# Squares of the first layer: one float32 matmul in the first five blocks, earlier in the step in the later ones

**Profiler page.** One profiled execution on the slowest core, in us unless ns is written; L12 is line 12 of the kernel. 1 busy time (PEld: TensorE's weight loads), 2 busy tenths in 40 slices (PEclk: granted clock), 3 DMA queues, 4 the chain that ended last, 5 costly groups with the idle time before them and its releaser, 6 DMA issues.

```text
span 236.1 us, 4153 instructions
## 1 busy us (share of the span) xinstructions
PE 206.6 (88%) x1488; PEld 152.7 (65%) x1488; DVE 173.3 (73%) x250; ACT 155.4 (66%) x327; POOL 139.9 (59%) x132
## 2 busy tenths in 40 slices
PE   0753894898988899999899899999998999999996
PEld 0231551555554577878677678787877787878995
DVE  4497996378989889898998778989878789731000
ACT  2514746486868778797887877878787868736103
POOL 3777778777777777777787777777776000000000
PEclk9975897699999999999999999999999999999999
DMA  4751695100000100010000010100000000000000
GB/s 121 155 202 14 177 386 154 11 11 13 4 10 7 12 8 9 6 16 6 9 8 10 6 12 6 12 7 10 7 8 7 0 0 3 0 0 4 0 3 0
DMA packets 9305, 8.47 MB, mean 36 GB/s; under 512 B 5507, under 2 KB 8195, under 8 KB 9156
## 3 DMA queue, kind: packets, MB, share of 16 engines
q1 hardware_dynamic: 4760, 6.64, 9.1%
q0 software_dynamic: 4096, 1.06, 4.9%
q10 hardware_dynamic: 428, 0.50, 0.8%
HBM read 7.85 MB, written 0.01 MB: 33 GB/s over the span
## 4 chain that ended last, share of the span: by engine, by line
PE 57%; DVE 5%; ACT 4%; issue 3%; DVEq 0%; ACTq 0%
PE top_ps L902 9%; PE sums_ps L877 7%; PE h_ps L845 7%; PE h_ps L852 6%; PE h_ps L846 6%; PE h_ps L1049 4%; PE outer_ps L829 3%; PE top_ps L928 2%; PE turn_ps L868 2%; PE top_ps L915 1%; PE top_ps L920 1%; ACT products_hi L550 1%; PE turn_ps L807 1%; DVE stack L415 1%; PE h_ps L840 1%
## 5 line engine op out<-in xcount | busy, mean ns | idle before, releaser
L324 POOL DMA_INDIRECT emb<-table,rows_sb x128 | 139.7, 1091 | 42.0 <-issue 38.7
L444 DVE TENSOR_TENSOR products_lo<-products,products_hi 128x1024 fp32r<-128x1024 f32 (+1 forms) x54 | 53.2, 1006 | 19.5 <-ACT products_hi L550 16.6
L550 ACT ACTIVATE products_hi<-products 128x1024 fp32r<-128x1024 f32 (+1 forms) x54 | 46.5, 880 | 14.7 <-issue 9.3
L845 PE MATMUL h_ps<-products_hi,w_hi 128*128 128x512 f32 x86 | 41.9, 487 | 0.0
L432 DVE TENSOR_TENSOR products<-outer_ps,kept 128x1024 f32<-128x1024 f32 x32 | 38.8, 1211 | 2.6 <-ACT kept L550 1.9
L550 ACT ACTIVATE sums<-sums_ps 128x320 f32<-128x320 f32 x61 | 26.6, 437 | 12.3 <-PE sums_ps L877 11.3
L846 PE MATMUL h_ps<-products_hi,w_lo 128*128 128x512 f32 x86 | 34.3, 399 | 0.0
L902 PE MATMUL top_ps<-sums,w_sb 128*128 128x128 f32 x234 | 31.4, 279 | 0.5 <-issue 0.5
L902 PEld LDWEIGHTS top_ps<-sums,w_sb 128*128 128x128 f32 x234 | 29.4, 192 | 2.4 <-issue 1.2
L852 PE MATMUL h_ps<-products_lo,w_hi 128*128 128x512 f32 x86 | 26.0, 405 | 0.0
L877 PE MATMUL sums_ps<-diag,h1t 64*128 64x160 f32 x248 | 25.2, 322 | 0.0
(11 more groups left out here) (109 smaller groups left out, 285.9 us busy)
## 6 DMA issues: line engine op xcount, KB each, us to landing
w_sb<-w SPq DMA_DIRECT2D x1, 2496.0 KB, 12.0
emb<-table,rows_sb POOLq DMA_INDIRECT x128
wtop_sb<-wtop SPq DMA_DIRECT2D x2, 512.0 KB
parts<-hot_sb SPq DMA_DIRECT2D x45, 7.0 KB, 1.8
hot_all<-rows_dram SPq DMA_DIRECT2D x1, 672.0 KB
sums<-hot_table ACTq DMA_DIRECT2D x1, 464.0 KB, 3.9
sums<-w_ab SPq DMA_DIRECT2D x1, 448.0 KB, 5.3
sums<-w_ba SPq DMA_DIRECT2D x1, 448.0 KB, 6.3
```

What stands on the lines that cost most here:

```text
L324: nc.gpsimd.indirect_dma_start(emb[k][:, j, :], None, table, bass.IndirectOffsetOnAxis(ap=rows_sb[:, n, j:j + 1], axis=0),).then_inc(gathe ...
L444: nc.vector.tensor_tensor(products_lo[h][:, tiles, :], products[h][:, tiles, :], products_hi[h][:, tiles, :].bitcast(F32), ALU.subtract).t ...
L550: return nc.scalar.activation(out_, in_, ACT.Copy)
L845: nc.tensor.matmul(h1_ps[:], w0_hi[:, w, :], hi, start=(w == 0 and not exact), stop=False)
```

**Starting point.**

| what | value |
|---|---|
| median of 3 runs | 237.09 us (236.38 to 237.78) |
| the profiled execution: its time, its span | 237.91 us, 236.1 us |
| PE busy | 206.6 us, 88% of the span |
| DVE, ACT busy | 173.3 us (73%), 155.4 us (66%) |
| POOL (gathers) busy | 139.9 us (59%), to 182.1 us |
| PE waits, all: for w0 or w1 at L840 | 3.5 us, 1 time |
| PE waits, all: for h_sb at L868 | 4.3 us, 3 times |
| PE waits, all: for top_sb at L937 | 1.0 us, 2 times |
| DVE, one split of the squares (L451) | 0.75 us |

**Computes.**

```python
e = stack([tbl_f[ids[:, f]] for f in range(39)], axis=1)      # [512, 39, 16]
h1 = einsum('bfd,bqd,hfq->bhd', e, e, W0)                     # h = 128
h2 = einsum('bfd,bqd,hfq->bhd', e, h1, W1)
z = concatenate([h1, h2], axis=1).sum(axis=2)                 # [512, 256]
u = relu(concatenate([z, dense_ctx], axis=1) @ W_top1 + b_top1)   # 512
u = relu(u @ W_top2 + b_top2)                                     # 256
y = u @ W_top3
```

**Modification.** For blocks 0 to 4 (`EXACT_BLOCKS`) the squares are multiplied in float32 with weights masked to one row of each field (`w0_squares`), with no split on DVE and no second activation on ACT. For the later blocks the split of the squares follows directly on the low parts, and the matmul of the squares moves from the end of the step to the middle. ACT's copy of h, DVE's split and the order of ACT's copies move with it. The second layer's 13 fields of a step are one piece at the step's end instead of three (6, 2 and 5). The last matmul of the top network and the copy of y go to the next step. The waits for `w1` and for the top network's weights go from before step 1 to the first use. The idle-time matmuls (`keep_warm`) of the first steps wait for, and write, something else.

```diff
 def split_squares(n):                                   # DVE
+    if n < EXACT_BLOCKS:
+        return
-    dve.wait_ge(squares_ready, 2 * (n + 1))
+    dve.wait_ge(squares_ready, 2 * (n + 1) - EXACT_BLOCKS)
...
 def step(n, k, more=2):                                 # DVE
     take_lo(n, 1, False)
+    split_squares(n)
     if more:
         multiply(n + 1, k + 1, 0, False)
-    split_squares(n)
-    if more:
         take_lo(n + 1, 0, False)
...
+nc.vector.tensor_scalar(w0_squares[:], w0_ab_sb[:, TILES, :],
+                        masks_sb[:, PER_TILE + 2:PER_TILE + 3], None, ALU.mult)
...
 def step(...):                                          # ACT
     square(n, k, False)
-    take_h1t(n - 1)
     if first:
         take_second(n + 1, k + 1)
+    take_h1t(n - 1)
+    if c and k % CHUNK_BLOCKS == 1:
+        keep_y(c - 1)
     take_hi(n, 1, False)
+    square_hi(n, k, False)                              # nothing for n < EXACT_BLOCKS
     if mlp:
         keep_top1(c, 0)
     if more:
         keep_outer(n + 1, k + 1, 0, False)
         keep_middle(n + 1, k + 1, False)
-    keep_sums(n - 1, k - 1, sums_c, [0])
-    square_hi(n, k, False)
-    keep_sums(n - 1, k - 1, sums_c, [1])
+    keep_sums(n - 1, k - 1, sums_c, [0, 1])
     if mlp:
         keep_top1(c, 1)
     if more:
         take_hi(n + 1, 0, False, [0])
+    keep_h1(n, False)
...
-    keep_h1(n, False)
-    if mlp:
-        keep_y(c)
...
-act.wait_ge(top_loaded, 5 * DMAS_IN)
 for n in range(EARLY, BLOCKS):
+    if n == DENSE_STEP:
+        act.wait_ge(top_loaded, 5 * DMAS_IN)
...
 def layer_squares(n):                                   # TensorE
+    if n < EXACT_BLOCKS:
+        pe.wait_ge(squares_ready, n + 1)
+        nc.tensor.matmul(h1_ps[:], w0_squares[:], squares[:],
+                         start=False, stop=True).then_inc(h1_done, 1)
+    else:
+        pe.wait_ge(squares_split, n + 1 - EXACT_BLOCKS)
+        nc.tensor.matmul(h1_ps[:], w0_hi[:, TILES, :], squares_hl[:],
+                         start=False, stop=True).then_inc(h1_done, 1)
...
 def step(n, k, half, c, last=False):                    # TensorE
     if first:
         layer_hi(n, 0, False)
-    else:
-        place_outer(n, k, 1, False)
     if mlp:
         top1(c, 0)
-    some_z2(0)
     turn(n - 1, n + 1)
+    if c and phase == 1:
+        top3(c - 1)
...
         if phase == 0:
             layer_hi(n, 1, False)
             if mlp:
                 top1(c, 1)
             layer_lo(n, 1)
+            layer_squares(n)
             for c_, u in LOOKED_UP.get(n, ()):
                 look_up(c_, u)
-            some_z2(1)
-        else:
-            if not last:
-                place_rows(n + 1, k + 1)
-            if mlp:
-                for m in range(M2):
-                    top2(c, m)
-            some_z2(2)
     sum_over_d(n - 1, k - 1, between)
-    layer_squares(n)
-    if n <= CHUNK_BLOCKS:
-        pe.wait_ge(product_ready, 4 * (n + 1))
-        keep_warm(5, outer_ps[:, 2, :])
-    if mlp:
-        top3(c)
+    if not last:
+        place_rows(n + 1, k + 1)
+        place_outer(n + 1, k + 1, 1, False)
+    if n < CHUNK_BLOCKS:
+        pe.wait_ge(sums_ready, SUMS * (n - 1) + 3)
+        keep_warm(5, sums_ps[:, 0, :])
+    if mlp:
+        for m in range(M2):
+            top2(c, m)
+    elif c is not None:
+        z2(c, range((phase - 1) * FIELDS // 3, phase * FIELDS // 3))
...
-pe.wait_ge(w1_loaded, DMAS_IN)
-pe.wait_ge(top_loaded, 5 * DMAS_IN)
```

More of the change, by code:

```diff
@@ L59 @@
 TOP1_HALVES = (range(0, M1 // 2), range(M1 // 2, M1))
-Z2_CUTS = (0, 6, 8, FIELDS // 3)
 EARLY = 1
@@ L143, in dlrm_cin_tower @@
         products_lo = [sb(f"products_lo{i}", [P, PER_HALF, COLS], F32R) for i in range(2)]
+        w0_squares = sb("w0_squares", [P, H], F32)
         squares = sb("squares", [P, COLS], F32)
@@ L147, in dlrm_cin_tower @@
         h1t = sb("h1t", [P, GROUPS, H], F32)
-        masks_sb = sb("masks_sb", [P, PER_TILE + 2], F32)
+        masks_sb = sb("masks_sb", [P, PER_TILE + 3], F32)
         diag = [sb(f"diag{i}", [P, PER_TILE, GROUPS * SLOTS], F32) for i in range(2)]
@@ L529, in _ @@
             dve.wait_ge(select_loaded, 3 * DMAS_IN)
+            nc.vector.tensor_scalar(w0_squares[:], w0_ab_sb[:, TILES, :], masks_sb[:, PER_TILE + 2:PER_TILE + 3], None,
+                                    ALU.mult).then_inc(w0_step, 1)
             nc.vector.scalar_tensor_tensor(w0_hi[:, TILES, :], w0_hi[:, TILES, :].bitcast(F32),
@@ L586, in square @@
             def square(n, k, first):
-                if not first:
-                    act.wait_ge(squares_split, n)
+                if 0 < n <= EXACT_BLOCKS:
+                    act.wait_ge(h1_done, n)
+                elif n:
+                    act.wait_ge(squares_split, n - EXACT_BLOCKS)
                 nc.scalar.activation(squares[:], kept[k % 2][:, 0, :], ACT.Square) \
@@ L594, in square_hi @@
             def square_hi(n, k, first):
-                if not first:
-                    act.wait_ge(h1_done, n)
+                if n < EXACT_BLOCKS:
+                    return
+                act.wait_ge(h1_done, n)
                 nc.scalar.activation(squares_hl[:], kept[k % 2][:, 0, :], ACT.Square) \
@@ L856, in layer_squares @@
             def layer_squares(n):
-                pe.wait_ge(squares_split, n + 1)
-                nc.tensor.matmul(h1_ps[:], w0_hi[:, TILES, :], squares_hl[:],
-                                 start=False, stop=True).then_inc(h1_done, 1)
+                if n < EXACT_BLOCKS:
+                    pe.wait_ge(squares_ready, n + 1)
[5 more added lines that the diff above has]
+                                     start=False, stop=True).then_inc(h1_done, 1)
             def turn(n, rows):
@@ L897, in z2 @@
                 if fields[0] == 0:
+                    if c == 0:
+                        pe.wait_ge(w1_loaded, DMAS_IN)
                     pe.wait_ge(sums_ready, SUMS * CHUNK_BLOCKS * (c + 1))
@@ L908, in top1 @@
                 if half == 0:
+                    if c == 0:
+                        pe.wait_ge(top_loaded, 5 * DMAS_IN)
                     pe.wait_ge(z2_ready, c + 1)
@@ L968, in step @@
                     pe.wait_ge(dense_split, 2)
[L970 to L974, removed]
                 first = n == EARLY
@@ L1081, in _ @@
             keep_warm(6, sums_ps[:, 0, :])
-            pe.wait_ge(w0_step, 4)
+            pe.wait_ge(w0_step, 5)
             pe.wait_ge(ident_loaded, DMAS_IN)
@@ L1196 @@
     assert len(done) == PAIRS
-    masks = np.zeros((P, PER_TILE + 2), np.float32)
+    masks = np.zeros((P, PER_TILE + 3), np.float32)
     for r in range(P):
@@ L1203 @@
         masks[r, PER_TILE + 1] = -1.0 if kind == "weights_lo" else 0.0
+        masks[r, PER_TILE + 2] = 1.0 if kind == "hi" else 0.0
     id_data = np.stack([ids, size, last, first_row], axis=1)
```

**Outcome.** The kernel now needs 1.6% more time.

The changed kernel takes 241.08 us (240.55 to 242.58, 4 runs) against 237.44 us (236.38 to 238.68, 4 runs) of the kernel before: a ratio of 1.0162, 95% interval 1.0093 to 1.0230. It is slower, by 3.6 us between the medians and 3.8 us by the ratio; the interval lies above 1 as a whole. A ratio in this document is formed from the single runs with its interval, and it need not equal the quotient of the medians.

The account below looks back on a forecast made before the run. The prediction took GpSimd's gathers to cap gains up to step 13 and TensorE to be nearly full from step 5. Gains of 1.5 us at the front, 11 x 0.3 and 0.7, about 5 us, gave 232.0 us, range 229.0 to 235.5.

Parts of the forecast that it names:

- The wait for the second layer's weights ahead of step 1: Before step 1, TensorE waits 3.48 us for weights not needed until step 5; the change was to remove this wait.
- Only about 1.5 us of it stays: At the front, in the first steps: gathered rows land no earlier, so the gain there was put at 1.5 us.
- Closing the first layer in mid-step and copying h there: At the head of the first blocks' steps: most of TensorE's wait for copied h goes, counted as 4 x 1.4 us.
- The strongest way to the other side: TensorE meets the squares' split: 0.3 us new wait in 11 steps, front's gain lost, about 239 us; slower had chance 0.07.
- The float32 matmul fits into the time that is freed: First five blocks: well under 1 us of matmul added to each fits freed time; DVE is spared a 0.75 us split.
- The second layer in one piece gives about 0.3 us a step: From step 5, TensorE nearly full: one piece, fewer switches and no wait at top3 give about 0.3 us in 11 steps.
- No wait ahead of the top network's last matmul: At top3, which waits for top2's copy: 1.0 us by the rows, entered in the sum as 0.7 us.
- The gathers cap the gain up to the last block: Up to step 13, rows landing 2.07 us after last issue cap gains: about 1 us first, at most 7 at the end.

**Why the prediction was wrong.**

I forecast 232.0 us and measured 241.08: the sign was wrong. **The main cause is the new order of ACT's, DVE's and TensorE's work around the squares and the copy of h: put alone into the kernel before, it made it 1.33% slower (interval 0.77 to 1.89%; 240.83 against 236.75 us). The second layer in one piece, alone, cost 0.77% (0.45 to 1.09%; 239.41 against 237.11 us).** Taken the other way round it agrees: with the second layer put back into three pieces, the changed kernel, which kept the new order, was still 1.34% slower than the one before. The two parts sum to 2.10%, which the intervals do not separate from the 1.62% of the whole change.

- *The wait for the second layer's weights ahead of step 1, 3.48 us, goes away.* It did, and step 1 began 4.2 us earlier. *Only about 1.5 us of it stays, since the gathered rows come no earlier.* The mechanism was right, the size was not: TensorE waited 3.56 us for block 2 in step 1 instead, and the weights' waits moved alone gave 0.2 us, nothing that can be told from noise (236.73 against 236.91 us).
- *Closing the first layer in mid-step and copying h there takes away most of the wait at the turn*, the place where TensorE transposes h. This step failed. The wait for h did go (4.3 us in three waits to none), but the turn also waits for `diag`, the spread rows, and the wait for h was only the one that ended last. In step 3 of the kernel before, `diag` ended at 77.17 and the copy of h at 77.66, so half a microsecond was all that could be had, where I had counted 1.4 us in each of four steps (5.6 us, more than the table's 4.3). `diag` ends a chain on ACT: rounding, copy of the sums, first part of the next rows, second part, `diag`. The change put the copy of h (0.58 us) into that chain, ahead of the sums' copy, and with split squares also the 0.75 us split ahead of DVE's products. With the new order alone the `diag` of step 3 came 1.2 us later in the step, and the turn 0.8 us later; steps 2 to 4 lost 1.9 us. I subtracted the wait that the profile named and did not redo the sum with the next one behind it.
- *The strongest way to the other side was 0.3 us of new wait in each of 11 steps, as TensorE meets the split of the squares right behind the low parts.* The time it gave, 239 us, is near the measured one, but that is luck: no wait of TensorE for the split squares is among those of the changed kernel. With the new order alone, the loss from step 5 on lay mostly (1.8 us) in the three stretches into the top network's steps, where TensorE waited 0.72, 0.37 and 0.37 us for the second layer's copied result ahead of the top network's first matmul.
- *The float32 matmul fits into the time that is freed, and DVE is spared 0.75 us a block.* Half right: with the float32 squares alone nothing changed (236.77 against 236.75 us), so at the old place the spared DVE time was not on the path. At the new place it was: with the squares split there, steps 2 and 3 took 0.8 us longer (25.12 against 24.32 us).
- *The second layer in one piece gives about 0.3 us a step, by fewer switches and since TensorE is full.* This failed too. A fuller TensorE does not make the piece's place free. Six of the thirteen fields had stood in the gap ahead of the turn, where TensorE waits for others. Moved behind the turn, they left it idle for 2.59 us at the end of step 4. In this execution the granted clock fell afterwards: 0.65 of full speed over 4.9 us, so partly at the lower level, 1.2 GHz, and a matmul of 512 columns took 0.63 instead of 0.39 us. The Trainium skill, "TensorE: Matmul & The Clock Gate", section "What's actually happening", says that the gate knows two levels and that activity opens it. The trace agrees on the levels, with 0.50 from 89.5 to 92.5 us and 1.00 from 93 us on, and the clock rose while TensorE was busy. The dip's price is shown: the stretch from the turn of step 5 to that of step 6 took 12.48 us with it, and 10.92 us without it, in the changed kernel with its squares split. Its cause is not: that run had a hole of 2.73 us in the same place and kept 1.00. With idle-time matmuls in the hole, and with six fields put back in step 5 alone, the clock stayed at 1.00 too and steps 4 to 7 were 1.24 and 1.28 us shorter, about the price of the dip, but neither kernel's time against the one before was clearly lower (1.76% and 1.45% over it, against 1.62%).
- *No wait ahead of the top network's last matmul, 0.7 us.* That wait went (1.0 us to none), but 1.2 us of waits for the second layer's copied result stand ahead of the top network's first matmul instead. No run took this move alone.
- *The gathers cap the gain up to the last block.* Right in kind, wrong in size. I took the 2.07 us from the end of a gather to the landing from the first gather of block 3 instead of the last of block 2, whose issue ended at 36.83, so its rows landed 3.9 us later, while the weights were being loaded. By the same slip I took the first gather of block 4 for the last of block 3, which ended at 48.08. Later, with little other traffic, ACT's waits for blocks 3 and 4 ended 1.45 and 1.33 us behind the last issue, in the kernel before with the second layer in one piece. By that block 3 had some 1.7 us of slack (an estimate from 51.20 - 48.08 - 1.45), and not none. The Trainium skill, "Perfetto Trace Analysis", section "DMA Instruction — SWDGE (GPSIMD)", says why there is such a gap: the recorded end of such a DMA is the end of writing descriptors, not of moving data. The traces agree: the waits for the rows ended at least 1.33 us after it. From step 5 on the gathers were never the limit: in the changed kernel the last block's rows were taken 12.1 us after their last issue ended (9.1 before).

What is not settled: which of the moved calls makes how much of the 1.33%. The trace shows the split and the copy of h in the chain of the first blocks, and the waits ahead of the top network's first matmul, which the squares' matmul and the third outer matmul used to cover. The idle-time matmuls were changed as well. None was taken away by itself.

**What to carry to other kernels.**

When a wait is to be removed, look up what ends second there, and add to its chain all that the move puts ahead of it on any engine; the wait's length is only an upper bound of the gain. Independent work that stands in a gap is worth its place: move it, and the gap can stay while the work is paid elsewhere. A start that comes earlier gains nothing if the next input still lands at its own time.

**What the runs showed of the hardware.**

An idle stretch of 2.59 us of TensorE was followed by a granted clock of 0.65 over the next 4.9 us, and one of 2.02 us in another run by 0.88 over 14 us. But idle stretches of 2.73, 2.17 and 2.00 us in other runs left it at 1.00 in the 4.9 to 5.5 us behind them, as did the waits of 1.28 to 1.56 us at the turns of steps 2 to 4 of the kernel before; so in these runs the length of the wait alone did not decide. A float32 matmul of 128x512 took 0.95 us until the next one started, its float32r counterpart 0.32 us. Where ACT waited for the rows of block 2, beside the weight loads, the wait ended 3.8 to 5.0 us after the recorded end of the block's last indirect gather; for blocks 3 and 4, later, it was 1.3 to 1.5 us.
